# Four groups of the last FFN inside the last attention bodies, an FFN that runs four groups ahead, and a low-rank product in column tiles

## The edit

Six things. (1) The transposes of groups 0 to 3 and their low-rank products are issued inside the attention bodies 14 and 15 and just behind them; their normalised rows are made in bodies 12 to 15. (2) In the FFN the transposes and the low-rank product run four groups ahead (`LEAD`), with four buffers for the low-rank result; a transpose of each half has its own semaphore step. (3) The low-rank product is computed as two column tiles: U1 is held once (64 columns), tokens 0 to 255 go to partitions 0 to 63 and tokens 256 to 511 to partitions 64 to 127 of bank 4, and DVE splits it in four operations. (4) POOL splits V1, in attention body 1, in place of DVE in the last body. (5) The first two hidden products of group 0 stand before the output product of the last batch, and the wait for the last update of x moves to the first output product of the FFN. (6) The last four attention bodies and all FFN bodies on PE, ACT and DVE are unrolled rather than in loops.

```diff
@@ -61,6 +61,8 @@
...
 MASK_ROW = 3 * HD
 STACK_DMAS = 3 * QH + 1
+LEAD = 4
+TAIL = 4
 KB = 1024
@@ -139,12 +141,27 @@
...
+def over_batches(eng, body):
+    body(0, 0)
+    body(1, 1)
+    with eng.Fori(1, (B - TAIL) // 2) as i:
+        body(2 * i, 0)
+        body(2 * i + 1, 1)
+    for b in range(B - TAIL, B):
+        body(b, b % 2)
 def beyond(b, n):
...
 def is_last(b, n):
     return isinstance(b, int) and b == n - 1
+def is_at(b, n):
+    return isinstance(b, int) and b == n
@@ -195,7 +212,7 @@
...
         bq_col = sb("bq_col", [P, DK])
         neg_row = sb("neg_row", [B, S])
-        u1_sb = sb("u1_sb", [P, DK, 2 * RANK])
+        u1_sb = sb("u1_sb", [P, DK, RANK])
         v1_sb = sb("v1_sb", [P, F // P, P])
@@ -311,13 +328,14 @@
...
             c_inv = [sb(f"c_inv{h}", [P, TS, QH], F32, st) for h in range(2)]
         with ExitStack() as st:
-            sb("c_last", [P, 18 * KB + KB // 2], F32, st)
-            d_xn = [sb(f"d_xn{s}", [P, GT, D], F32, st) for s in range(2)]
-            d_xnT = [sb(f"d_xnT{s}", [P, DK, GROUP], F32, st) for s in range(2)]
-            d_pT = [sb(f"d_pT{s}", [P, GROUP], F32R, st) for s in range(2)]
             v1_hi = sb("v1_hi", [P, F // P, P], F32R, st)
             v1_lo = sb("v1_lo", [P, F // P, P], F32R, st)
+            d_xn = [sb(f"d_xn{s}", [P, GT, D], F32, st) for s in range(2)]
+            d_pT = [sb("d_pT0", [P, GROUP], F32R, st)]
+            sb("c_last", [P, 72 * KB // 4], F32, st)
+            d_xnT = [sb(f"d_xnT{s}", [P, DK, GROUP], F32, st) for s in range(2)]
             d_h = [sb(f"d_h{s}", [P, 2, GROUP], F32, st) for s in range(2)]
+            d_pT += [sb(f"d_pT{s}", [P, GROUP], F32R, st) for s in range(1, LEAD)]
             d_qT = [sb(f"d_qT{s}", [P, HALF], F32, st) for s in range(2)]
@@ -414,8 +432,7 @@
...
         ]
         loads_d = [
-            (u1_sb[:, :, 0:RANK], u1.rearrange("(c p) r -> p c r", p=P)),
-            (u1_sb[:, :, RANK:2 * RANK], u1.rearrange("(c p) r -> p c r", p=P)),
+            (u1_sb[:], u1.rearrange("(c p) r -> p c r", p=P)),
             (v1_sb[0:RANK], v1.rearrange("r (c f) -> r c f", f=P)),
@@ -650,6 +667,15 @@
...
                     stats_b(NG // 2 + 2 * b)
                     stats_b(NG // 2 + 2 * b + 1)
+                if is_at(b, 1):
+                    split_v1()
+            def split_v1():
+                pool.wait_ge(s_wd, 16 * len(loads_d))
+                pool.wait_ge(b_x2, NG)
+                nc.gpsimd.tensor_copy(v1_hi[:], v1_sb[:]).then_inc(s_v1, 1)
+                pool.wait_ge(s_v1, 1)
+                nc.gpsimd.tensor_tensor(v1_lo[:], v1_sb[:], v1_hi[:].bitcast(F32), ALU.subtract).then_inc(s_v1, 1)
@@ -657,7 +683,7 @@
...
             bias_c(0)
             split_k(1)
-            over_pairs(pool, B, body_c)
+            over_batches(pool, body_c)
             next_stats(B - 1, 1, TS, n_mv[1], n_tmp[1], c_nstat, c_npre, c_next, B)
@@ -890,38 +916,50 @@
...
                 op.then_inc(c_v_ok, 1)
-            def xnT_d(n, s):
-                need(act, d_xT_ps, n + 1)
+            def xnT_d(n, c):
+                need(act, d_xT_ps, 2 * n + 2 - c)
                 need(act, d_p_ps, n - 1)
-                for c in range(DK):
-                    op = nc.scalar.copy(d_xnT[s][:, c, :], bank[4 + c][:])
-                op.then_inc(d_xT_ok, 1)
+                nc.scalar.copy(d_xnT[n % 2][:, c, :], bank[4 + c][:]).then_inc(d_xT_ok, 1)
             def body_c(b, s):
                 last, first, ahead = is_last(b, B), is_first(b), not beyond(b + 2, B)
+                before_last = is_at(b, B - 2)
                 exps_c(b, 0, 0)
                 exps_c(b, 0, 1)
+                if last:
+                    xnT_d(1, 0)
                 if not first:
...
                 if ahead:
                     ctxT_c(b + 2, s, 1)
+                if before_last:
+                    xnT_d(0, 1)
+                if last:
+                    xnT_d(2, 1)
                 if not first:
                     update_c(b - 1, 1 - s, 1)
-                if last:
-                    xnT_d(0, 0)
                 if not last:
...
                 if ahead:
                     ctxT_c(b + 2, s, 0)
+                if before_last:
+                    xnT_d(0, 0)
                 exps_c(b, 1, 0)
                 exps_c(b, 1, 1)
+                if last:
+                    xnT_d(2, 0)
                 if not last:
...
                 if ahead:
                     xnTq_c(b + 2)
+                if before_last:
+                    xnT_d(1, 1)
+                if last:
+                    xnT_d(3, 1)
+                    xnT_d(3, 0)
                 update_c(b, s, 0)
@@ -940,7 +978,7 @@
...
             v_c(0, 0)
             xnTq_c(1)
-            over_pairs(act, B, body_c)
+            over_batches(act, body_c)
             probsT_c(B - 1, 1)
@@ -955,15 +993,17 @@
...
                 op.then_inc(d_h_ok, 1)
-            def body_d(n, s):
+            def body_d(n):
                 hidden_d(n, 0)
                 hidden_d(n, 1)
-                if not is_last(n, NG):
-                    xnT_d(n + 1, 1 - s)
+                if n + LEAD < NG:
+                    xnT_d(n + LEAD, 1)
+                    xnT_d(n + LEAD, 0)
                 hidden_d(n, 2)
                 hidden_d(n, 3)
-            over_pairs(act, NG, body_d)
+            for n in range(NG):
+                body_d(n)
@@ -1318,31 +1358,36 @@
...
                 op.then_inc(c_out_ps, 1)
-            def xnT_d(n, s):
+            def xnT_d(n, c):
                 need(pe, d_xn_ok, n + 1)
-                need(pe, d_p_ok, n)
-                need(pe, d_y_ok, 2 * (n - 2))
+                if c == 0:
+                    pe.wait_ge(c_vraw, B)
+                    need(pe, d_p_ok, n)
+                else:
+                    pe.wait_ge(c_q_ok, B)
+                    need(pe, d_xT_ok, 2 * n - 1)
+                    need(pe, d_y_ok, 2 * (n - LEAD - 1))
+                for k in range(GT):
+                    op = nc.tensor.transpose(bank[4 + c][:, k * P:(k + 1) * P],
+                                             d_xn[n % 2][:, k, c * P:(c + 1) * P], ident[:])
+                op.then_inc(d_xT_ps, 1)
+            def lowrank_d(n):
+                if n == 0:
+                    pe.wait_ge(s_wd, 16 * len(loads_d))
+                need(pe, d_xT_ok, 2 * n + 2)
                 for c in range(DK):
-                    for k in range(GT):
-                        op = nc.tensor.transpose(bank[4 + c][:, k * P:(k + 1) * P],
-                                                 d_xn[s][:, k, c * P:(c + 1) * P], ident[:])
-                op.then_inc(d_xT_ps, 1)
-            def lowrank_d(n, s):
-                if is_first(n):
-                    pe.wait_ge(s_wd, 16 * len(loads_d))
-                need(pe, d_xT_ok, n + 1)
-                for c in range(DK):
-                    op = mm(bank[4][:], u1_sb[:, c, :], d_xnT[s][:, c, :], start=c == 0, stop=c == DK - 1)
+                    for half in range(2):
+                        op = mm(bank[4][half * RANK:(half + 1) * RANK, 0:HALF], u1_sb[:, c, :],
+                                d_xnT[n % 2][:, c, half * HALF:(half + 1) * HALF], start=c == 0, stop=c == DK - 1)
                 op.then_inc(d_p_ps, 1)
...
             def body_c(b, s):
                 last, first, ahead = is_last(b, B), is_first(b), not beyond(b + 2, B)
+                before_last = is_at(b, B - 2)
                 scores_c(b, s, 0)
                 if last:
-                    pe.wait_ge(c_q_ok, B)
-                    pe.wait_ge(c_vraw, B)
-                    xnT_d(0, 0)
+                    xnT_d(1, 0)
                 if not last:
@@ -1352,6 +1397,11 @@
...
                 if ahead:
                     ctxT_c(b + 2, s, 1)
+                if before_last:
+                    xnT_d(0, 1)
+                if last:
+                    lowrank_d(1)
+                    xnT_d(2, 1)
                 if not first:
@@ -1360,19 +1410,30 @@
...
                 if not first:
                     update_c(b - 1, 1 - s, 1)
+                if before_last:
+                    xnT_d(0, 0)
                 scores_c(b, s, 1)
                 if ahead:
                     ctxT_c(b + 2, s, 0)
+                if last:
+                    xnT_d(2, 0)
                 if not first:
...
                 if ahead:
                     k_c(b + 2, s, 4, range(0, 1))
+                if before_last:
+                    lowrank_d(0)
                 if last:
-                    lowrank_d(0, 0)
+                    lowrank_d(2)
                 probsT_c(b, 0)
...
                     k_c(b + 2, s, 4, range(1, DK))
                     xnT_c(b + 2, s)
+                if before_last:
+                    xnT_d(1, 1)
+                if last:
+                    xnT_d(3, 1)
+                    xnT_d(3, 0)
                 update_c(b, s, 0)
@@ -1397,27 +1458,22 @@
...
             pe.wait_ge(c_vraw, 1)
             pe.wait_ge(b_ok[3], 2 * PAIRS)
```

(127 more changed lines are left out.)

## The program it belongs to

```python
def _layernorm(x, axis=-1, eps=1e-05): ...            # (x - mean) / sqrt(var + eps)

def _L1_xattn_ref(src, tgt, src_mask, tgt_mask, W_src, b_src, W_tgt, b_tgt, W_out, b_out):
    ...
    scores = jnp.einsum('bthd,bshd->bhts', q, k) / np.sqrt(HEAD_DIM)
    scores = jnp.where(src_mask[:, None, None, :] == 0, -jnp.inf, scores)
    attn = jax.nn.softmax(scores, axis=-1)
    tgt_update = jnp.einsum('bhts,bshd->bthd', attn, v).reshape(b, t, OUT_SIZE)
    cat_tgt = jnp.concatenate([tgt, tgt_update], axis=2)
    return jnp.einsum('btf,of->bto', cat_tgt, W_out) + b_out

def _L1_ffn_ref(x, U1, V1, b1, U2, V2, b2):           # D_MODEL, D_FF, RANK = 256, 1024, 64
    P = jnp.einsum('bsd,dr->bsr', x, U1)
    H = jax.nn.gelu(jnp.einsum('bsr,rf->bsf', P, V1) + b1)
    Q = jnp.einsum('bsf,fr->bsr', H, U2)
    return jnp.einsum('bsr,rd->bsd', Q, V2) + b2

# x: 16 x 256 x 256 float32, ctx_2048: 16 x 256 x 512 float32
x = x + jnp.tanh(g_xattn[0]) * _L0_xattn_ref(_layernorm(x), ctx_2048, ...)
x = x + jnp.tanh(g_ffn[0]) * _L0_ffn_ref(_layernorm(x), ...)
x = x + jnp.tanh(g_xattn[1]) * _L1_xattn_ref(ctx_2048, _layernorm(x), mask, mask, ...)
x = x + jnp.tanh(g_ffn[1]) * _L1_ffn_ref(_layernorm(x), ...)
return x
```

## Baseline

| what | value |
|---|---|
| median of 3 runs | 761.21 us (759.81 to 761.99) |
| the profiled execution's own time | 759.31 us |
| its span in the profile | 757.6 us |
| PE busy | 692.4 us (91%) |
| PEld busy | 487.4 us (64%) |
| DVE busy | 514.6 us (68%) |
| ACT busy | 417.1 us (55%) |
| POOL busy | 204.1 us (27%) |
| share of PE in the chain that ended last | 73% |

### Profiler output for the unedited kernel

The page is one execution under the profiler, slowest core; times in us unless marked ns, Lnnn a source line. Parts: engine busy times, 40 slices in busy tenths (PEclk is TensorE's granted clock), DMA queues, the critical chain, the costliest instruction groups (busy, mean ns, idle before and its releaser), DMA issues.

```text
span 757.6 us, 12438 instructions
## 1 busy us (share of the span) xinstructions
PE 692.4 (91%) x3842; PEld 487.4 (64%) x3842; DVE 514.6 (68%) x962; ACT 417.1 (55%) x1119; POOL 204.1 (27%) x276
## 2 busy tenths in 40 slices
PE   2859999999999997898999999999999987799996
PEld 1645565544543466677888888888888865556554
DVE  6676467666774478787888787778887877433423
ACT  3666565435555535546656755665566555345452
POOL 5554434300110032342233132223322320312120
PEclk9989999999999999899999999999999999999999
DMA  6721114710000021444333444433334330001112
GB/s 198 251 84 56 56 57 164 152 55 1 1 0 1 0 66 47 113 113 111 69 79 80 108 111 112 111 78 80 78 98 111 84 84 0 1 1 56 45 39 83
DMA packets 46022, 57.48 MB, mean 76 GB/s; under 512 B 14081, under 2 KB 24481, under 8 KB 45857
## 3 DMA queue, kind: packets, MB, share of 16 engines
q1 hardware_dynamic: 45984, 57.03, 28.0%
HBM read 27.52 MB, written 4.19 MB: 42 GB/s over the span
## 4 chain that ended last, share of the span: by engine, by line
PE 73%; DVE 9%; ACT 9%; issue 4%; SPq 2%; DMA 2%; POOL 1%; DVEq 0%; ACTq 0%; POOLq 0%
PE bank L1046 11%; PE bank L1305 7%; ACT c_p L868 6%; PE bank L1284 6%; PE bank L1232 6%; PE bank L1058 5%; PE bank L1425 4%; PE bank L1298 4%; PE bank L1250 4%; PE bank L1271 4%; PE bank L1022 3%; DVE c_nmx L1722 3%; PE bank L1026 2%; PE bank L1416 2%; SPq L495 2%
## 5 line engine op out<-in xcount | busy, mean ns | idle before, releaser
L868 ACT ACTIVATE c_p<-bank,c_nmx 128x256 f32<-128x256 f32 x256 | 117.2, 486 | 34.1 <-DVE c_nmx L1722 34.1
L1046 PE MATMUL bank<-b_o,cw 128*128 128x512 f32 x192 | 90.8, 603 | 0.0
L1735 DVE TENSOR_TENSOR c_p<-c_p,c_inv 128x1024 f32<-128x1024 f32 x64 | 90.0, 1408 | 1.1
L1722 DVE TENSOR_REDUCE c_nmx<-bank 128x4 f32<-128x1024 f32 x64 | 75.4, 1220 | 20.0 <-PE bank L1271 19.9
L1284 PE MATMUL bank<-ident,c_p 128*128 128x128 f32 x512 | 67.8, 284 | 10.6 <-ACT c_p L868 10.6
L1284 PEld LDWEIGHTS bank<-ident,c_p 128*128 128x128 f32 x512 | 60.8, 147 | 18.4 <-ACT c_p L868 12.3
L954 ACT ACTIVATE d_h<-bank,b_col 128x512 f32<-128x512 f32 x64 | 39.6, 685 | 43.9 <-PE bank L1417 43.9
L1232 PE MATMUL bank<-c_ctxT,wsrcT 128*128 128x256 f32 x256 | 62.1, 388 | 1.4 <-ACT c_ctxT L844 1.4
L724 ACT ACTIVATE b_h<-bank,cb 128x512 f32<-128x512 f32 x48 | 32.9, 686 | 54.0 <-PE bank L1046 54.0
L1742 DVE COPY c_pT<-bank 128x512 f32<-128x512 f32 x64 | 44.0, 688 | 25.8 <-PE bank L1284 25.8
L1046 PEld LDWEIGHTS bank<-b_o,cw 128*128 128x128 f32 x192 | 34.3, 190 | 41.5 <-issue 41.2
(11 more groups left out here) (188 smaller groups left out, 1393.1 us busy)
## 6 DMA issues: line engine op xcount, KB each, us to landing
c_stack<-c_parts SPq DMA_DIRECT2D x192, 128.0 KB
a_ctx<-in_ctx SPq DMA_DIRECT2D x16, 512.0 KB, 3.6
c_ctx<-in_ctx SPq DMA_DIRECT2D x16, 512.0 KB, 3.4
out_x<-x_sb SPq DMA_DIRECT2D x8, 512.0 KB, 2.9
x_sb<-in_x SPq DMA_DIRECT2D x3, 1024.0 KB, 10.8
mask_b<-in_mask_BxS_fk SPq DMA_DIRECT2D x1, 2048.0 KB, 12.6
x_sb<-in_x SPq DMA_DIRECT2D x2, 512.0 KB, 7.6
wsrc_raw<-in_L_xattn_W_src SPq DMA_DIRECT2D x1, 1024.0 KB, 6.8
```

Source lines behind the costliest of these rows:

```text
L868: op = nc.scalar.activation(c_p[hg][:, tc, j, :], scores(tc)[:, j, :], ACT.Exp, bias=c_nmx[hg][:, tc, j:j + 1], accum_out=c_sum[hg][:, tc, ...
L1046: op = mm(bank[2 * u + h][:], cw1[:, c, h * P:(h + 1) * P], b_o[n % LANES][:, c, :], start=c == 0, stop=c == DK - 1)
L1722: v.tensor_reduce(c_nmx[hg][:, tc, :], scores(tc), AXIS.X, ALU.max, negate=True)\
L1735: v.tensor_tensor(pr, pr, c_inv[hg][:, :, js].unsqueeze(3).to_broadcast([P, TS, 2, S]), ALU.mult)\
```

## A guess before measuring

TensorE was taken to set the pace in the last FFN, a chain of maxima, exponentials and copies at the attention's end. 5.2 + 2.8 + 2.1 + 5.5 - 2 - 2 - 1.5 = 10.1, so 751.1 us, between 745.5 and 756.5.

## Measured

New time over old: 1.0108, so slower.

The changed kernel took 769.25 us (median of 4 runs, 768.76 to 771.51) against 761.6 us of the kernel before beside it (4 runs, 759.81 to 762.73): a ratio of 1.0108, 95% interval 1.0091 to 1.0125. It is slower by 7.7 us; 751.1 us was forecast.

What follows compares the result with a forecast made beforehand.

Steps and rivals of the forecast that it cites:

- three low-rank products gone: In the FFN: three low-rank products leave the stage, a gain of 5.2 us.
- four shorter: In the FFN: four low-rank products get 0.7 us shorter each as column tiles, a gain of 2.8 us.
- two sets of transposes gone: In the FFN: the transposes of groups 2 and 3 leave, about 1.06 us each, a gain of 2.1 us.
- waits without filler: In the FFN: groups 4 to 7 wait about 0.5 us each for their first activation, a loss of 2 us.
- the seam: From attention to FFN: the second product comes 5.5 us earlier, its transposes included, with groups ready and hidden products first.
- price of the low-rank product in column tiles: In the FFN: eight instructions at 0.13 us make 1.0 us, against about 1.7 in a filled stream.
- the term of 2: Before the last batch's first maxima: VectorE's group 0 split and group 2 rows, about 3.0 us, some 2 on the chain.
- the term of 1.5: GpSimd's split of V1, two passes over 1024 elements, and the early rows on VectorE cost 1.5 us.
- priced at 3 us: Last body: group 3's transpose, ahead of the update, waits for VectorE's group 2 split; near 3 us, already off the 5.5.
- The slow case that was forecast: Inserted work stretches bodies 12 to 15 and V1's split starves the score stacks, 14 us, 765 us; slower had chance 0.04.

Runs made afterwards that it cites:

- VectorE's order: Changed kernel with VectorE's early rows and group 0's low-rank split moved behind the maxima of bodies 14 and 15; 764.34 us, ratio 1.0057.
- bank 4's order: Changed kernel with the last body's low-rank products and group 3 transposes in bank 4 moved behind the attention's own steps; 763.95 us, ratio 1.0033.
- the seam's order: Changed kernel with group 4's rows ahead of the last update of x and GpSimd's biases held, attention bodies as changed; 763.53 us, ratio 1.0042.

## Looking back

### Why the prediction was wrong

The forecast was 751.1 us, a gain of 10.1; the change cost 7.7. The main cause is the order of the inserted work in the engines' queues. The attention bodies are a chain (scores, maxima, exponentials, transposes, copies, update), and in the last four of them steps of the next stage were put ahead of that chain's own steps on VectorE and TensorE. The same work in a mended order (VectorE's inserted work behind the maxima, TensorE's work in bank 4 behind the attention's own, the rows of group 4 ahead of the last update of x, and GpSimd's biases held until the rows of four groups ahead are made) took 746.87 us, a ratio of 0.9835 (0.9803 to 0.9867) to the kernel before, against 1.0108 of the change: 2.7% between them with no work removed.

**The gain inside the FFN: right in mechanism, and partly hidden.** The forecast had three low-rank products gone (5.2) and four shorter (2.8), two sets of transposes gone (2.1), less 2 for waits without filler: 8.1 us. With the order mended, the FFN from its first second product to the end shrank from 96.16 to 86.87 us, 9.3. The transposes were counted one set short: behind the first second product stood six sets of eight before and stand three now, about 3.2 us, which makes the sum 9.2 (the forecast had the third set in the seam, where group 4's set stands in its place). In the changed kernel the stretch shrank by 5.1 alone, as the collision told below stood in it. The waits without filler were sized nearly right: four of 0.43 to 0.45 us, 1.75 in all, where the kernel before had one. The price of the low-rank product in column tiles was right too: from its start to that of the next instruction it went from 1.7 to 1.0 us, and the tiles alone made the kernel before 4.8 us faster.

**The loss in bodies 12 to 15: seen in kind, far too small.** The forecast gave VectorE's work ahead of the last batch's maxima 2 us, and the rows made early together with GpSimd's split of V1 1.5. Up to the last scores the loss was 2.17 + 4.85 + 2.48 = 9.5 us. The last of the three is the term of 2, and near it. The step that failed is the term of 1.5, which measured 7.0: the rows of groups 0 and 1 stood directly before the maxima of batches 13 and 14, where the chain begins. Each time the four rows took 2.69 us, beside GpSimd's key split, and TensorE then waited 1.8 us for exponentials; the first time 2.17 us were lost at the full clock, the second time 4.85 with the clock at 0.94 and slower transposes behind the wait. With this work moved behind the maxima, the rows of groups 0 to 2 and the first split cost 1.9 us in place of 9.5 (43.71 + 22.27 + 22.25 against 86.37 before). V1's split cost nothing that shows: the starts of the scores from the first batch up to batch 11 keep their distance to the kernel before within 0.3 us.

**The seam: the failed step that weighed most.** From the last scores to the first second product 5.5 us were to be gained; 6.7 were lost. Two things were wrong. The transposes of group 3 into bank 4, put ahead of the attention's last updates, were priced at 3 us from the diff; but TensorE waited twice (2.14 us for ScalarE's copy of group 2, 3.75 for VectorE's split), and the transposes between and behind ran at the half clock. With the bank 4 work alone put behind the attention's own steps, the stretch fell from 33.26 to 26.48 us: 6.8 in place of 3. The other was not seen at all: VectorE made the rows of group 4 behind the last update of x, so TensorE waited 3.18 us for them with four other groups ready. With those rows made early and the biases held, and nothing else altered, the stretch took 29.40 us, 3.9 less. With the whole order mended it took 22.20 us, 4.4 less than before the change; most of the 5.5 was there to be had.

**The biases: not foreseen.** GpSimd's bias of a group follows the rows of that group. Made early, the rows released five biases at once, 11.8 us in one piece, beside VectorE's rows of group 5. In the changed kernel:

```profile
675.32 11.78 POOL L692 TENSOR_TENSOR x_sb<-x_sb,b_b 128x1024 f32<-128x1024 f32 x5
...
683.36 0.42 DVE L1908 COPY d_qT<-bank 128x256 f32<-128x256 f32 x1
...
683.82 4.08 DVE L1820 TENSOR_SCALAR d_xn<-x_sb,mu,rstd 128x256 f32<-128x256 f32 x4
```

The four rows took 4.08 us against 1.38 alone, TensorE waited 2.65 us for them and ran its next transposes at the half clock. The biases themselves kept their 2.35 to 2.41 us each, beside VectorE and without it: VectorE alone paid. The Trainium skill, GPSIMD Engine Reference, 1. Specifications, has GpSimd share its SBUF interfaces with VectorE, with contention for VectorE instructions of a two-port mode or with two SBUF inputs. The trace agrees as far as it goes: the rows were slowed threefold, a VectorE product of two SBUF tiles (128 x 1024) took 2.07 us beside GpSimd at 614.47 against 1.22 alone, and the copy from PSUM beside the same biases kept its 0.42 us; in which mode the rows ran no line shows. With group 4's rows early and the biases held, and the attention bodies as changed, the kernel took 763.53 us, ratio 1.0042 against 1.0108.

**The slow case that was forecast.** The prediction gave 0.04 to a slower kernel: bodies 12 to 15 stretched and the score stacks starved by V1's split, 14 us in all, 765 us. The stretching came; the starving did not. The bodies lost 9.5 us up to the last scores, the rest was lost in the seam, and at 769.25 us the kernel was slower than even this case.

**The clock: a follower, not the cause.** Where TensorE idled, its granted clock fell to the lower of its two levels (1.2 of 2.4 GHz) for a part of the time. Windows of the changed kernel:

```profile
633.00:641.00 8.00, 5.61 (x29) 4.37 (x30) 5.01 (x7) 5.30 (x19) 0.00 (x0) 0.57 0.01 2
641.00:649.00 8.00, 6.15 (x45) 4.52 (x44) 5.86 (x13) 4.95 (x19) 0.00 (x0) 1.00 0.00 1
649.00:658.00 9.00, 5.04 (x28) 4.10 (x28) 6.63 (x14) 1.99 (x4) 1.44 (x3) 0.75 0.00 0
658.00:667.00 9.00, 8.93 (x64) 5.96 (x64) 3.01 (x6) 2.13 (x4) 0.00 (x0) 0.68 0.01 2
```

and the same windows of the kernel with all orders mended:

```profile
633.00:641.00 8.00, 8.00 (x62) 5.93 (x56) 5.96 (x10) 4.02 (x16) 0.00 (x0) 1.00 0.00 1
641.00:649.00 8.00, 5.28 (x52) 3.96 (x52) 7.84 (x18) 3.65 (x10) 1.44 (x3) 1.00 0.00 0
649.00:658.00 9.00, 9.00 (x63) 6.66 (x61) 4.70 (x11) 5.48 (x10) 0.00 (x0) 1.00 0.01 2
658.00:667.00 9.00, 9.00 (x57) 5.37 (x56) 4.45 (x14) 4.02 (x8) 3.41 (x4) 1.00 0.00 0
```

The number behind POOL's is the granted clock. It was 0.57, 0.75 and 0.68 where TensorE had waited 4.01 us (up to 635.39), 2.14 (up to 649.28) and 3.75 (up to 658.07), and 1.00 in the other windows. Two of these hold idle time as well, 1.85 us in the changed kernel and 2.72 in the mended one (641 to 649), so not every idle time shows in the clock of its own window. Where it fell, the wait was paid a second time: behind the one of 4.01 us sixteen transposes took 3.76 us, where they take 1.91 at the full clock, and at 658 to 667 us TensorE was busy 8.93 of 9 us at two thirds of its speed. The Trainium skill, TensorE: Matmul & The Clock Gate, Part 1: The HAM clock gate, says that the gate follows how busy TensorE has lately been; the two tables agree in that each window below 1.00 holds or follows a wait. The clock's share can be read where two kernels have the same order. The one in which only the seam was mended has the changed kernel's order in the attention bodies, and its clock happened to stay higher there:

```profile
594.40:618.99 24.59, 22.00 (x157) 18.30 (x153) 19.83 (x28) 14.18 (x47) 6.95 (x8) 1.00 0.32 74
618.99:641.95 22.96, 17.02 (x127) 12.65 (x126) 17.99 (x30) 13.48 (x45) 1.04 (x3) 0.93 0.26 61
```

The stretches of the changed kernel for the same work took 26.26 us at 0.94 and 23.60 at 0.86. So of the 7.3 us lost in the two (against 21.41 and 21.12), 2.3 at least go with the clock, and 5.0 stay at a clock of 1.00 and 0.93. Over the whole loss the two were not measured apart; what was altered was the order, and the mean granted clock of the whole kernel went from 0.968 to 0.984 with all of it mended.

**What stays open.** The three partial repairs (VectorE's order, bank 4's order, the seam's order) gave 0.51, 0.75 and 0.66% by their ratios, 1.9 together, and all of them 2.7%; the rest may be their interplay (the collision grew to a wait of 5.34 us once the attention's end was mended and the biases were not) or lie in the intervals, which are up to 0.3% wide to either side. Behind the maxima the inserted work is not free either: in the mended kernel TensorE waits 3.79 us in the last body for VectorE's split of group 0, where it waited 3.43 us for group 0's rows before the change, and the stretch up to the last scores takes 22.27 us against 21.12. How much of VectorE's loss is the place in its queue and how much the meeting with GpSimd was not measured.

### What to carry to other kernels

Idle time of an engine says that work fits, not where: in an in-order queue, put the next stage's work behind the head of the chain of the present one (here the maxima) and behind its last consumer (the update), and never let a shared bank's wait stand before a step that doesn't need the bank. Running n groups ahead on one engine helps only if the producers on the others run ahead too, and work that is released by the early product may start in a burst; give it a bound. When a prediction adds up the engine time that is moved, check each inserted instruction against its two neighbours in its queue, on every engine: here the stretches up to the FFN's first second product lost 16.2 us, and the FFN gained 5.1.

### What the runs showed of the hardware

- Four VectorE row operations over 128 x 256 float32 in SBUF took 1.35 to 1.38 us alone, 2.69 beside GpSimd's key split, and 3.40, 4.08 and 6.77 beside one or more of GpSimd's biases over 128 x 1024: up to fivefold. Six biases of the changed kernel took 2.35 to 2.41 us each, with VectorE at work beside them or not.
- A float32 product of 128 x 64 weights with 2 x 256 tokens in two column tiles took 1.0 us from its start to the next instruction's, eight instructions, where the full width took 1.7 with four; VectorE's four operations of 64 x 256 for the split took 1.71 us against 1.38 for two wider ones, off the path in the FFN.
- Sixteen transposes took 1.91 us at the full clock and 3.4 to 3.8 in stretches where the granted clock was 0.57 and 0.75.
